# Cross attention: rough scores from 64 contraction rows, the two heads in alternate row halves of TensorE

**Profile.** One profiled execution on the slowest core, in us unless ns is written; L12 is line 12 of the kernel. 1 busy time (PEld: TensorE's weight loads), 2 busy tenths in 40 slices (PEclk: granted clock), 3 DMA queues, 4 the chain that ended last, 5 costly groups with the idle time before them and its releaser, 6 DMA issues. The chain is left out here.

```text
span 4472.4 us, 72410 instructions
## 1 busy us (share of the span) xinstructions
PE 3532.7 (79%) x24289; PEld 2070.3 (46%) x24704; DVE 2949.4 (66%) x3577; ACT 2029.6 (45%) x2368; POOL 733.0 (16%) x314
## 2 busy tenths in 40 slices
PE   0137999999999999999626877885788799888887
PEld 0133565656565666666312433442333356444443
DVE  8974878777777777777372577777141333268888
ACT  2332666666666666666132454454001023046665
POOL 3551100000010101010001234235000000022322
PEclk6558999999999999999868887886899875899999
DMA  2223312222121303040024544442602200356666
GB/s 76 85 99 115 97 50 81 66 66 76 55 90 41 100 32 115 16 125 7 22 87 155 152 125 130 149 142 83 217 0 87 88 0 0 115 217 254 246 253 222
DMA packets 136293, 462.24 MB, mean 103 GB/s; under 512 B 14907, under 2 KB 32827, under 8 KB 130523
## 3 DMA queue, kind: packets, MB, share of 16 engines
q1 hardware_dynamic: 134878, 457.14, 30.3%
q0 software_dynamic: 1344, 4.26, 0.3%
HBM read 424.59 MB, written 19.99 MB: 99 GB/s over the span
## 5 line engine op out<-in xcount | busy, mean ns | idle before, releaser
L676 DVE TENSOR_TENSOR xh_prob_low<-xh_prob 128x1024 bf16<-128x1024 f32 x512 | 626.3, 1225 | 210.8 <-ACT xh_prob L573 210.8
L573 ACT ACTIVATE xh_prob<-xh_ps 128x1024 f32<-128x1024 f32 x512 | 523.3, 1023 | 285.4 <-PE xh_ps L468 259.8
L465 PE MATMUL xh_ps<-xh_v_parts,xh_prob 128*128 (+1 forms) x4096 | 422.1, 220 | 0.3 <-DVE xh_prob_low L676 0.3
L468 PE MATMUL xh_ps<-xh_v_parts,xh_prob_low 128*128 (+1 forms) x4096 | 409.1, 192 | 0.0
L455 PE MATMUL xh_ps<-xh_q_low_max,xh_k_high_one 128*128 128x512 bf16 x1024 | 397.3, 388 | 12.3
L465 PEld LDWEIGHTS xh_ps<-xh_v_parts,xh_prob 128*128 128x128 bf16 x4096 | 367.9, 97 | 57.9 <-DVE xh_prob_low L676 0.4
L1463 PE MATMUL tk_ps<-tk_keys,tk_qs 65*128 65x512 f32 x512 | 289.7, 710 | 126.5 <-ACT tk_scores L1514 107.4
L468 PEld LDWEIGHTS xh_ps<-xh_v_parts,xh_prob_low 128*128 128x128 bf16 x4096 | 362.1, 98 | 57.5
L598 POOL TENSOR_TENSOR xh_v_parts<-xh_prob,xh_v_parts 128x512 f32 x128 | 143.1, 1118 | 1463.1 <-ACT xh_v_parts L540 1463.1
L2614 POOL TENSOR_TENSOR moe_wd_parts<-moe_wd,moe_wd_parts 128x2048 bf16<-128x2048 f32 x40 | 163.5, 4107 | 1160.5 <-ACT moe_wd_parts L2453 1160.5
L453 PE MATMUL xh_ps<-xh_q_high,xh_k_parts 128*128 128x512 bf16 x792 | 310.3, 392 | 13.9 <-ACT xh_q_low_max L566 12.3
(11 more groups left out here) (477 smaller groups left out, 5991.0 us busy)
## 6 DMA issues: line engine op xcount, KB each, us to landing
xh_ctx<-ctx_parts SPq DMA_DIRECT2D x130, 768.0 KB, 4.4
tk_ctx<-ctxN SPq DMA_DIRECT2D x80, 768.0 KB, 4.4
moe_wg<-E_rg SPq DMA_DIRECT2D x22, 2048.0 KB, 7.6
moe_wu<-E_ru SPq DMA_DIRECT2D x22, 2048.0 KB, 7.6
moe_wd<-E_rd SPq DMA_DIRECT2D x22, 2048.0 KB, 8.1
tk_keys<-topk_keys SPq DMA_DIRECT2D x66, 520.0 KB
xh_k_high_one<-xh_k_parts SPq DMA_DIRECT2D x256, 64.0 KB, 2.0
ssm_context<-ctxT SPq DMA_DIRECT2D x16, 768.0 KB, 5.4
```

The lines of the kernel that those rows point to most:

```text
L465: pe.matmul(ps[:, b, at:at + 2 * XE + 1], phigh[u][:, h, t * P:(t + 1) * P], vv[:, gt, h, 0:2 * XE + 1], start=(first and at == 0), stop=F ...
L468: ins = pe.matmul(ps[:, b, at + XE:at + 2 * XE + 1], plow[u][:, h, t * P:(t + 1) * P], vv[:, gt, h, XE:2 * XE + 1], start=False, stop=last ...
L573: act.activation(prob[u][:, :, :], ps[:, 2 + 2 * (u % 2):4 + 2 * (u % 2), :], ACT.Exp, scale=XSCALE).then_inc(p_ready, 1)
L676: dve.tensor_tensor(plow[u][:, :, :], prob[u][:, :, :], phigh[u], ALU.subtract).then_inc(p_low, 1)
```

**Timings so far.**

| what | value |
|---|---|
| median of 3 runs | 4476.4 us (4474.18 to 4480.72) |
| the profiled execution | 4474.12 us, span 4472.4 us |
| TensorE busy over the span | 3532.7 us (79%) |
| VectorE busy over the span | 2949.4 us (66%) |
| ScalarE busy over the span | 2029.6 us (45%) |
| rough matmuls (L445), mean of one | 390 ns |
| maxima from PSUM (L640), mean of one | 1219 ns |
| low parts of the keys (L630), mean of one | 689 ns |

**Reference program.**

```python
def _L0_xattn_ref(x, cond, w_q, w_k, w_v, w_out, b_out):
    q = (x @ w_q).reshape(B, SQ, N_HEADS, D_HEAD)          # SQ = 512, 16 heads of 64
    k = (cond @ w_k).reshape(B, SKV, N_HEADS, D_HEAD)      # SKV = 8192
    v = (cond @ w_v).reshape(B, SKV, N_HEADS, D_HEAD)
    attn = jnp.einsum('bqhd,bkhd->bhqk', q, k) * scale
    attn = jax.nn.softmax(attn, axis=-1)
    out = jnp.einsum('bhqk,bkhd->bqhd', attn, v).reshape(B, SQ, N_HEADS * D_HEAD)
    return out @ w_out + b_out
```

**Patch.** The rough scores use the keys' high part alone: 64 contraction rows, rows 0 to 63 for head 0 and 64 to 127 for head 1, and the matmuls of the two heads alternate. A block's rough scores come in two halves (k = 0, 1), each of two query tiles for both heads; head 0's go to VectorE's maximum, head 1's to ScalarE's copy. They wait for the high part instead of the low part. TensorE's order becomes: keys of block b, half 0 of block b-1, values of block b, half 1 of block b-1; the loop over blocks is written out. VectorE takes all four pieces of block b after the low part of block b+1.

```diff
-            def rough(pr, b, groups):
+            def rough(pr, b, k):
 
                 n = NGB * pr + b
-                for g in groups:
-                    h, tt = g // 2, 2 * (g % 2)
-                    if g == 0:
-                        pe.wait_ge(k_low, n + 1)
-                        pe.wait_ge(rough_copied, 2 * n)
-                    if g == 2:
-                        pe.wait_ge(rough_read, 2 * n)
-                    if g == 3:
-                        pe.wait_ge(rough_read, 2 * n + 1)
-                    for t in range(2):
-                        ins = pe.matmul(ps[:, rough_bank[g] + t, :], q1[h][:, (tt + t) * P:(tt + t + 1) * P],
-                                        k1[h][:, bass.ds(b * GB, GB)], start=True, stop=True)
-                    ins.then_inc(rough_done, 1)
+                if k == 0:
+                    pe.wait_ge(k_high, n + 1)
+                    pe.wait_ge(rough_copied, 2 * n)
+                else:
+                    pe.wait_ge(rough_read, 2 * n + 1)
+                for t in range(2):
+                    for h in range(2):
+                        s, at = half[h][0], (2 * k + t) * P
+                        ins = pe.matmul(ps[:, rough_bank[2 * k + h] + t, :], q1[h][s, at:at + P],
+                                        k1[h][s, b * GB:(b + 1) * GB], start=True, stop=True)
+                        if t:
+                            ins.then_inc(rough_done, 1)
...
-                rough(pr, 0, range(3))
+                rough(pr, 0, 0)
                 values(pr, 1, 1)
-                with pe.Fori(1, NGB // 2) as j:
-                    for u in range(2):
-
-                        keys(pr, 2 * j + u, u)
-                        rough(pr, 2 * j + u - 2, range(3, 4))
-                        values(pr, 2 * j + u, u)
-                        rough(pr, 2 * j + u - 1, range(3))
-                rough(pr, NGB - 2, range(3, 4))
-                rough(pr, NGB - 1, range(4))
+                rough(pr, 0, 1)
+                for b in range(2, NGB):
+                    keys(pr, b, b % 2)
+                    rough(pr, b - 1, 0)
+                    values(pr, b, b % 2)
+                    rough(pr, b - 1, 1)
+                for k in range(2):
+                    rough(pr, NGB - 1, k)
...
-                def copy_rough(b, g):
-                    act.wait_ge(rough_done, 4 * (NGB * pr + b) + g + 1)
-                    act.wait_ge(copy_used, 2 * (NGB * pr + b) + g // 2 - 1)
-                    act.copy(rcopy[g // 2], ps[:, rough_bank[g]:rough_bank[g] + 2, :]).then_inc(rough_copied, 1)
+                def copy_rough(b, k, first=False):
+                    n, bank = NGB * pr + b, rough_bank[2 * k + 1]
+                    act.wait_ge(rough_done, 4 * n + 2 * k + 2)
+                    act.wait_ge(copy_used, 2 * NGB * pr if first else 2 * n + k - 1)
+                    act.copy(rcopy[k], ps[:, bank:bank + 2, :]).then_inc(rough_copied, 1)
...
                 with act.Fori(1, NGB - 1) as b:
                     take_keys(b + 1)
-                    copy_rough(b - 1, 3)
+                    copy_rough(b, 0)
                     take_values(b + 1)
                     copy_rough(b, 1)
...
-                def maxima(b, groups, first=False):
...
+                def maxima(b, first=False):
+                    n = NGB * pr + b
+                    for k in range(2):
+                        bank = rough_bank[2 * k]
+                        dve.wait_ge(rough_done, 4 * n + 2 * k + 1)
+                        dve.tensor_reduce(tmax[:, k, :, b], ps[:, bank:bank + 2, :],
+                                          AX.X, ALU.max).then_inc(rough_read, 1)
+                        dve.wait_ge(rough_copied, 2 * n + k + 1)
                         if first:
-                            ins = dve.tensor_copy(runner[h], rcopy[h])
+                            ins = dve.tensor_copy(runner[k], rcopy[k])
                         else:
-                            dve.wait_ge(copy_used, 2 * (NGB * pr + b) + h - 1)
-                            ins = dve.tensor_tensor(runner[h], runner[h], rcopy[h], ALU.max)
+                            dve.wait_ge(copy_used, 2 * n + k - 1)
+                            ins = dve.tensor_tensor(runner[k], runner[k], rcopy[k], ALU.max)
                         ins.then_inc(copy_used, 1)
...
-                with dve.Fori(2, NGB - 1) as b:
+                maxima(0, first=True)
+                with dve.Fori(1, NGB - 1) as b:
                     keys_low(pr, b + 1)
-                    maxima(b - 1, range(3, 4))
-                    maxima(b, range(3))
...
+                    maxima(b)
+                maxima(NGB - 1)
```

More of the change, by code:

```diff
@@ L550, in _ @@
                 take_values(0)
-                act.wait_ge(rough_done, 4 * NGB * pr + 2)
-                act.wait_ge(copy_used, 2 * NGB * pr)
-                act.copy(rcopy[0], ps[:, rough_bank[1]:rough_bank[1] + 2, :]).then_inc(rough_copied, 1)
+                copy_rough(0, 0, first=True)
                 take_values(1)
+                copy_rough(0, 1, first=True)
                 with act.Fori(1, NGB - 1) as b:
                     take_keys(b + 1)
-                    copy_rough(b - 1, 3)
+                    copy_rough(b, 0)
                     take_values(b + 1)
                     copy_rough(b, 1)
-                copy_rough(NGB - 2, 3)
+                copy_rough(NGB - 1, 0)
                 copy_rough(NGB - 1, 1)
-                copy_rough(NGB - 1, 3)
                 act.wait_ge(row_done, pr + 1)
@@ L633, in pair @@
             def pair(pr, last):
-                def maxima(b, groups, first=False):
[L636 to L643, removed]
+                def maxima(b, first=False):
[6 more added lines that the diff above has]
+                        dve.wait_ge(rough_copied, 2 * n + k + 1)
                         if first:
-                            ins = dve.tensor_copy(runner[h], rcopy[h])
+                            ins = dve.tensor_copy(runner[k], rcopy[k])
                         else:
-                            dve.wait_ge(copy_used, 2 * (NGB * pr + b) + h - 1)
-                            ins = dve.tensor_tensor(runner[h], runner[h], rcopy[h], ALU.max)
+                            dve.wait_ge(copy_used, 2 * n + k - 1)
+                            ins = dve.tensor_tensor(runner[k], runner[k], rcopy[k], ALU.max)
                         ins.then_inc(copy_used, 1)
                 keys_low(pr, 1)
[L652 to L655, removed]
-                with dve.Fori(2, NGB - 1) as b:
+                maxima(0, first=True)
+                with dve.Fori(1, NGB - 1) as b:
                     keys_low(pr, b + 1)
-                    maxima(b - 1, range(3, 4))
-                    maxima(b, range(3))
-                maxima(NGB - 2, range(3, 4))
-                maxima(NGB - 1, range(4))
+                    maxima(b)
+                maxima(NGB - 1)
                 dve.wait_ge(copy_used, 2 * NGB * (pr + 1))
@@ L667, in pair @@
                 dve.wait_ge(rough_read, 2 * NGB * (pr + 1))
-                dve.tensor_reduce(rmax[:, :, 0, :], tmax[:, :, :, :], AX.X, ALU.max)
+                dve.tensor_reduce(rmax[:, 0, :, :], tmax[:, :, :, :], AX.X, ALU.max)
                 dve.wait_ge(run_link, pr + 1)
-                for h in range(2):
-                    ins = dve.tensor_reduce(rmax[:, h, 1, :], runner[h][:, :, 0:GB // 2], AX.X, ALU.max)
+                for k in range(2):
+                    ins = dve.tensor_reduce(rmax[:, 1, k, :], runner[k][:, :, 0:GB // 2], AX.X, ALU.max)
                 ins.then_inc(max_ready, 1)
```

**Forecast.** A wait loop through bank 2 was to bound each block at 6.87 to 7.31 us against TensorE's 5.88. The excess over 13 rounds in 8 pairs adds 102 to 148 us, less a few: 4590 us, range 4555 to 4632.

**After the run.** Run time went up by 1.8%.

The kernel takes 4561.49 us (median of 4 runs, 4559.15 to 4567.9) against 4478.56 us before (4474.18 to 4482.22): 83 us longer, a ratio of 1.0185, 95% interval 1.017 to 1.02. The profiled execution took 4559.15 us, its span is 4557.5 us.

The account below looks back on a forecast made before the run.

Parts of the forecast that it names:

- TensorE pays for an idle wait: Rough-score stage: TensorE, with about 2.2 us of work while the loop's waits run, idles over a microsecond a block.
- The 2.2 us: TensorE's rough matmuls and values while the loop waits, taken as 678.64 to 681.28 us less two rough matmuls.
- The sum of the loop: Waits through bank 2, from keys via copy, low part, maximum and rough half to next keys: 6.87 to 7.31 us.
- The hand-over of the maximum to TensorE: Loop term between VectorE's first maximum and the second rough half: about 0.2 us, estimated from another hand-over of 0.19.
- the rough half with overlap: Loop term for four rough matmuls on TensorE: 0.43 us if row halves overlap, the low end of 0.43 to 0.87.
- Whether the two row halves overlap: Rough matmuls on TensorE: eight cost 1.74 us a block, or 0.87 if the halves overlap; both held open.
- 102 to 148 us in all: Time added in the rough-score stage: 1.0 to 1.4 us excess in 13 rounds of each of 8 pairs.
- VectorE keeps its work: Rough-score stage: VectorE and ScalarE keep all their work; VectorE was busy 17.19 of 20 us before.
- The rival outcome: VectorE runs ahead, the loop never closes, blocks take VectorE's 5.2 to 5.5 us: about 4430 us; faster given 0.06.

**Why the prediction was right, and where it missed.**

**Main cause.** The kernel became 83 us slower because the new order closes a loop of waits. The rough scores of a block of 512 keys come in two halves, and the second half reuses PSUM banks that VectorE's first maximum of the same block must have read. VectorE takes that maximum only after the low part of the next block's keys, and TensorE's following keys stand behind the rough half. With the reused bank alone moved, so that the half waits for ScalarE's earlier copy, the changed kernel took 4413.25 us against 4472.23 for the kernel before (ratio 0.9853). With VectorE's maximum put ahead of the low part and the bank left alone, it took 4413.73 us.

**TensorE pays for an idle wait, although it has less work: right.** It was busy 19.7 of 20 us in this stage and is now busy 15.4; every block has 1.53 us in which it waits for the maximum. The 2.2 us that the prediction called TensorE's rough matmuls and values in this time are the values alone; with the rough half it has 2.7 us of work there.

**The sum of the loop, 6.87 to 7.31 us a block against 5.88: right, a little under its lower end.** Measured is 6.84 us: hand-over 0.20, copy 1.17, hand-over 0.19, low part 1.39, gap 0.03, maximum 1.23, hand-over 0.05, rough half 0.54, keys 2.05. The hand-over of the maximum to TensorE was estimated too high, 0.2 for 0.05; the rough half with overlap was set too low, 0.43 for 0.54. The keys (1.94 for 2.05) and their hand-over to ScalarE (0.28 for 0.20) miss by one cause and nearly cancel: ScalarE starts 2.24 us after the first key matmul, as before (2.22), and only the rough half that follows the keys starts about 0.1 us later. So the close agreement at the lower end is in part luck.

**Whether the two row halves overlap, held open: they do.** Four matmuls in alternate halves occupy TensorE for 0.54 us (672.80 to 673.34), as long as two neighbours in one half (680.05 to 680.59 with the 64 rows in the old order), and four with 128 rows take 0.87 (686.40 to 687.27 with the new order and 128 rows). Two steps of 0.217 make 0.43; the remaining 0.1 us is lost where the form changes, and the rough half that follows the keys starts 2.05 instead of 1.94 us behind their start for the same reason, as far as the traces show it. The Trainium skill says of both ("TensorEngine Tiling (Array Packing)", Key Properties) that tiles work in parallel and that a change of tiling mode drains TensorE. The trace agrees with the first by these 0.54 us for four; the 0.1 us at a change fits the second, though no run shows that a drain is what it is spent on.

**102 to 148 us in all: the size was off.** In the stage itself the time came as summed: 12.8 us a pair, 102.1 us at the end of the cross attention. But the span grew by 85.1 us. The step that failed is the silent one that nothing else would move: from that point to the end the kernel before needed 4472.4 - 2129.1 = 2343 us and the changed one 4557.5 - 2231.2 = 2326 us. In the traces of the four other kernels this untouched part took 2332 to 2339 us. So it scatters over 17 us among six traces, about as much as runs of the kernel before differ from each other (4468.96 to 4484.06 us). Of the 17 us, 10 lie in one later stage, that of the tiles tk (734 us from first to last matmul before, 724 in the changed kernel, 719 to 728 in the four others). Why the kernel before has the longest is not settled; no run was made for it. The forecast of 4590 us was 28 us too high, 17 us of it from this, the rest mostly from the overlap and the hand-overs, which the middle of the range set too long. The sum's own lower end is 4476 + 102 = 4578 us; that the measured 4561 lies in the range, which began at 4555, is owed to its margin and not to a term that foresaw the 17 us.

**VectorE keeps its work: wrong, without consequence.** Its busy time rose from 2949.4 to 3045.1 us, since the running maximum's mean went from about 700 to 1071 ns. In the changed kernel VectorE still waits 0.89 us a block for ScalarE, so this is off the path.

**The rival outcome, a faster kernel of about 4430 us paced by VectorE at 5.2 to 5.5 us a block: its mechanism was real, its condition was not met.** It needs the loop to be open. With the reused bank moved, VectorE ran without a gap, 5.52 us a block on average; with the maximum taken earlier, a shorter loop took 5.50 us. They took 4413.25 and 4413.73 us.

**What each part is worth.** The 64 rows in the old order, with the loop over blocks written out: 4439.51 us, 33 us faster than the kernel before. The new order with 128 rows: 4603.63 us, 131 us slower. Together they cost 83 us, less than 131 - 33 = 98, since in the loop the 64 rows shorten a wait that the order made: they take a block there from 7.17 to 6.84 us, 0.33 less, and in the old order from 5.88 to 5.67, 0.21 less.

**What to carry to other kernels.**

When a change reorders a pipeline, write down for each reused buffer who must have read it, what that reader does first, and what stands behind the waiting instruction; if this closes on itself within one step, add up the loop and compare it with the pace of the busiest engine, here 6.84 us against the 5.88 that TensorE took before. A saving on the busiest engine shows only when no such loop is longer. It is opened by cheap means: another bank, or the awaited reader one place earlier in its engine's order, each turned 83 us slower into 59 us faster than the kernel before.

**What the runs showed of the hardware that was not expected.**

**The row halves did not keep program order among each other.** In the kernel with the 64 rows in the old order the program names four matmuls of one half and then two of the other. The six took four steps of 0.217 us (1.03 us in all, where five steps would make 0.87 + 0.38 = 1.25). The waits for semaphores in the trace tell them apart: the first of the later two, which waits for VectorE's maximum, starts at 677.05, 13 ns after the first of the earlier four, while the third and fourth of those start at 677.48 and 677.70. So neighbours need not alternate exactly to overlap, and a semaphore that only counts finished groups does not say which group has finished: here the later two were done ahead of the third and fourth of the earlier four. Whether the engine or the build made this order, no run shows.

**VectorE's bf16 running maximum and GpSimd's subtraction exclude each other.** Both read their two inputs from SBUF. In the changed kernel GpSimd's instruction runs from 676.90 to 678.03; the running maximum is recorded from 677.03 to 678.57 (1.54 us instead of 0.69), ending 0.54 us after GpSimd. Where it started first, at 676.40 in the kernel with the new order and 128 rows, it kept its 0.69 us, and GpSimd's took 1.58 instead of 1.12 us. The trace books the wait as busy time of the one that came second, not as idle time, so a mean that grows (1071 ns) is the sign to look for. The Trainium skill describes this ("SBUF — State Buffer", SBUF: two separate sides) as an exclusive lock on a port pair that both engines share, held by the one that starts first for its whole instruction. Both traces agree, with 1.54 us on one side and 1.58 us on the other. The maximum read from PSUM is not held up: with the maximum taken ahead of the low part, it ran its 1.23 us from 678.85 beside GpSimd's 1.12 us from 678.80.
